# A transformer block with linear attention and routed experts: place directly behind choice, and routing steps later at the seam

### What does this kernel compute?

```python
x = x + attention(layernorm(x))          # CHUNK = 128, causal inside a sequence
x = x + ffn(layernorm(x))

# attention: q, k = elu(.) + 1
A = mask(qi @ ki.T)
out_i = (A @ vi + qi @ kv_sum) / (A.sum(-1) + qi @ key_sum + EPS)

# ffn
scores = softmax(xt @ gate_w.T)
idx = top_k(scores + gate_b, 2)          # the choice
routed = sum over the two chosen experts of scores[idx] * expert(xt)
shared = sh @ sw2.T + sb2
```

### What was edited?

In the loop, VectorE does `route_logits` ahead of `rsqrt`, and `route_place` directly behind `route_choice`, ahead of `residual` and `diagonal`. ScalarE does `route_exp` ahead of `feature_k`. TensorE does `place` ahead of `scores`. At the seam, TensorE does both halves of the last numerator together and each routing product behind one or more further unit products; ScalarE copies the last state ahead of the seed; VectorE does the last `route_place` behind `activate(1)` and `linear(2)`. `AHEAD` has an empty round, and the statistics of batches 11 to 15 come one or two rounds later.

```diff
--- before.py
+++ after.py
@@ -51,7 +51,7 @@
 BESIDE = [1, 2, 1, 2]
 
 
-AHEAD = [[0], [1], [2, 3, 4], [5, 6, 7], [8, 9, 10], [11, 12], [13], [14], [15]]
+AHEAD = [[0], [1], [2, 3, 4], [5, 6, 7], [8, 9, 10], [], [11], [12], [13], [14], [15]]
 
 YB, YB_OWN = 6, 4
 
@@ -570,11 +570,11 @@
                 feature_q(i)
                 if i >= 1:
                     seed_of(i + 1)
+                if i >= 3:
+                    route_exp(i - 3)
                 feature_k(i)
                 if i >= 1:
                     to_state(i - 1)
-                if i >= 3:
-                    route_exp(i - 3)
                 if i + 1 < NB:
                     norm1(i + 1)
                 to_v1(i)
@@ -586,8 +586,8 @@
                 if i >= 2:
                     to_ynT(i - 2)
 
+            to_state(NB - 1)
             seed_of(NB + 1)
-            to_state(NB - 1)
             route_exp(NB - 3)
             norm2(NB - 2)
             copy_h3(0, 0)
@@ -890,20 +890,20 @@
 
             for i in range(NB):
                 features_q(i)
+                if i >= 3:
+                    route_logits(i - 3)
                 if i >= 1:
                     rsqrt(i + 1)
-                if i >= 3:
-                    route_logits(i - 3)
                 features_k(i)
                 if i < 3:
                     norm_stats(i + 2, 0)
                 else:
                     route_choice(i - 3)
+                    route_place(i - 3)
                 if i >= 1:
                     residual(i - 1)
                 diagonal(i)
                 if i >= 3:
-                    route_place(i - 3)
                     norm_stats(i + 2, 0)
                 norm_stats(i + 2, 1)
                 if i >= NB - HELD + 3:
@@ -927,9 +927,9 @@
             route_choice(NB - 1)
             activate(0)
             gate(2)
-            route_place(NB - 1)
             activate(1)
             linear(2)
+            route_place(NB - 1)
             take_rows(0)
             activate(2)
             for u in range(3, NU):
@@ -1229,38 +1229,38 @@
                 else:
                     if i + 1 < NB:
                         turn_xn(i + 1)
+                    if i >= 3:
+                        place(i - 3)
                     scores(i)
-                if i >= 3:
-                    place(i - 3)
                 if i >= 2:
                     turn_yn(i - 2)
             sum_state(NB - 1)
 
             numerator(NB - 1, 0)
+            numerator(NB - 1, 1)
             logits(NB - 3)
-            numerator(NB - 1, 1)
             up(0, 0)
+            up(0, 1)
+            up(0, 2)
             turn_yn(NB - 2)
-            up(0, 1)
             place(NB - 3)
-            up(0, 2)
             up(0, 3)
+            up(1, 0)
             logits(NB - 2)
-            up(1, 0)
             up(1, 1)
             up(1, 2)
+            up(1, 3)
             turn_yn(NB - 1)
-            up(1, 3)
+            place(NB - 2)
             up(2, 0)
-            place(NB - 2)
             logits(NB - 1)
             up(2, 1)
             up(2, 2)
             up(2, 3)
-            place(NB - 1)
             turn_tile(3)
             pe.wait_ge(y_ready, NB)
             down(0)
+            place(NB - 1)
             down(1)
             for u in range(3, NU):
                 up(u, 0)
```

### What does the profiler show before the change?

One profiled execution on the slowest core, in us unless ns is written; L12 is line 12 of the kernel. 1 busy time (PEld: TensorE's weight loads), 2 busy tenths in 40 slices (PEclk: granted clock), 3 DMA queues, 4 the chain that ended last, 5 costly groups with the idle time before them and its releaser, 6 DMA issues.

```text
span 423.7 us, 8755 instructions
## 1 busy us (share of the span) xinstructions
PE 402.0 (95%) x2348; PEld 290.5 (69%) x2348; DVE 367.7 (87%) x1381; ACT 302.8 (71%) x706; POOL 265.8 (63%) x294
## 2 busy tenths in 40 slices
PE   7899899999999989799999999999999999999993
PEld 6578787789998884456565656677777868655551
DVE  5899999999999999889999877888787888888984
ACT  4779788899999945546777777778777787754311
POOL 4000677777777777777777777777777777773000
PEclk9999999999999999999999999999999999999998
DMA  7992129322223228743777768886778875114999
GB/s 224 307 247 43 62 71 178 101 84 77 75 78 106 77 77 242 214 142 113 196 214 200 203 186 279 282 266 195 264 228 278 285 244 199 47 54 151 416 378 271
DMA packets 61457, 77.93 MB, mean 184 GB/s; under 512 B 8928, under 2 KB 42592, under 8 KB 61408
## 3 DMA queue, kind: packets, MB, share of 16 engines
q1 hardware_dynamic: 52960, 59.92, 48.3%
q0 software_dynamic: 8448, 17.45, 11.8%
HBM read 50.45 MB, written 26.72 MB: 182 GB/s over the span
## 4 chain that ended last, share of the span: by engine, by line
PE 67%; DVE 23%; ACT 4%; issue 3%; DMA 1%; SPq 0%; DVEq 0%; ACTq 0%
PE bank L1184 31%; PE bank L1210 10%; PE bank L1179 8%; PE bank L1043 5%; DVE stats L635 4%; PE bank L1129 2%; DVE acc L682 2%; PE bank L1206 2%; DVE mv L642 2%; DVE arena L659 2%; PE bank L1097 1%; DVE r_idx L709 1%; DVE a_all L671 1%; PE bank L1160 1%; PE bank L1113 1%
## 5 line engine op out<-in xcount | busy, mean ns | idle before, releaser
L987 POOL DMA_INDIRECT res<-o_all,ids_of x136 | 134.0, 985 | 41.5 <-issue 40.6
L981 POOL DMA_INDIRECT disp<-ynb_all,slot x96 | 94.1, 981 | 67.6 <-DVE slot L741 39.4
L1184 PE MATMUL bank<-xT,wt 128*128 128x512 f32 x160 | 75.3, 593 | 0.0
L1184 PE MATMUL bank<-ynT,shared_w 128*128 128x512 f32 x128 | 59.4, 598 | 0.0
L558 ACT ACTIVATE o_all<-o_all,xg_all 128x128 f32<-128x128 f32 x136 | 43.2, 390 | 0.2
L1184 PEld LDWEIGHTS bank<-xT,wt 128*128 128x128 f32 x160 | 27.3, 191 | 19.1 <-issue 15.5
L981 POOL DMA_INDIRECT disp<-xg_all,slot x32 | 32.1, 1004 | 9.8 <-issue 9.8
L832 DVE SCALAR_TENSOR_TENSOR act<-lin,glu 128x512 f32<-128x512 f32 x50 | 35.1, 702 | 1.6
L1184 PEld LDWEIGHTS bank<-ynT,shared_w 128*128 128x128 f32 x128 | 22.8, 193 | 19.6 <-issue 19.1
L549 ACT ACTIVATE glu<-gate_act 128x512 f32<-128x512 f32 x50 | 31.3, 626 | 1.4 <-DVE gate_act L814 1.1
L543 ACT ACTIVATE xT<-bank 128x512 f32<-128x512 f32 x34 | 20.3, 598 | 15.5 <-PE bank L1043 15.0
(11 more groups left out here) (226 smaller groups left out, 988.2 us busy)
## 6 DMA issues: line engine op xcount, KB each, us to landing
wt<-wpack SPq DMA_DIRECT2D x20, 386.0 KB, 4.0
arena<-wpack SPq DMA_DIRECT2D x20, 386.0 KB, 4.5
xg_all<-disp SPq DMA_DIRECT2D x25, 260.0 KB, 4.2
ynb_all<-wpack SPq DMA_DIRECT2D x16, 386.0 KB
acc<-in_x SPq DMA_DIRECT2D x16, 256.0 KB, 5.6
arena<-res SPq DMA_DIRECT2D x8, 512.0 KB, 8.7
out<-acc SPq DMA_DIRECT2D x16, 256.0 KB, 4.2
ynb_all<-ynb_all SPq DMA_DIRECT2D x12, 256.0 KB, 2.7
```

What stands on the lines that cost most here:

```text
L981: pool.indirect_dma_start(out=disp, out_offset=bass.IndirectOffsetOnAxis(ap=slot[:, n, k, c:c + 1], axis=0), in_=ynb[b][:, k, c], in_offse ...
L987: pool.indirect_dma_start(out=res, out_offset=bass.IndirectOffsetOnAxis(ap=ids_of[:, j % 16, c:c + 1], axis=0), in_=o_sb[j % NO][:, c], in ...
L1184: pe.matmul(bank[k][:], w[:, k * P:(k + 1) * P], x, start=True, stop=True).then_inc(up_mm, 1)
```

### How fast was the old version?

| | |
|---|---|
| median of 3 runs | 427.42 us (425.14 to 428.3) |
| profiled execution | 425.45 us, span 423.7 us |
| busy, share of the span | PE 95%, DVE 87%, ACT 71%, POOL 63% |
| chain that ended last | PE 67%, DVE 23%, ACT 4% |
| q and k products of neighbouring batches on the chain | 118.47 and 127.25 us |
| the same further on: `r_idx` of the choice on the chain | 133.05, 142.20, 151.50, 160.52 us |
| one `route_logits`, from start to end | 122.01 to 122.41 us |
| `place` products behind `scores` | 117.70 to 117.97 us |
| first product of `scores` to the next q product | 116.14 to 118.30 us |

### What was predicted before the run?

TensorE was taken to set the loop's pace, VectorE and ScalarE close behind. From 427.4 us, adding 15.5 us for the loop and taking off 2 us at the seam gave 441 us, range 432 to 449.

### What happened to the run time?

Run time went up by 2.6%.

| | before | after |
|---|---|---|
| median | 426.49 us (425.14 to 428.3, 4 runs) | 437.96 us (437.7 to 438.23, 4 runs) |
| ratio, 95% interval | | 1.0262 (1.0228 to 1.0297) |
| span of the profiled execution | 423.7 us | 436.2 us |
| PE, DVE, ACT busy | 402.0, 367.7, 302.8 us | 408.4, 367.6, 302.8 us |
| q product to q product, four batches in mid-loop | 8.78 us | 10.10 us |

A forecast was written before the change was run, and what follows sets the result against it.

The forecast's parts named there:

- the scores would wait for the choice: TensorE in the loop: scores behind place start about 0.75 us later, 0.24 comes back, about 0.5 us a batch.
- the exponential ahead of the key feature would delay it: ScalarE in the loop: key feature at about 122.05 instead of 121.08, as the logits come late; 0.97 us a batch.
- this delay reaches TensorE only through choice and place: Loop: the later key feature makes choice, place and scores all slip another 0.97 us; no other route named.
- the strongest way to the other side: Exponential's wait hidden in slack, loop loses 0.5 us a batch (6.5), seam gives 6: 428 us; within 1% had chance 0.08.
- The loop: Thirteen routing batches at 1.5 us make 19 us, partly hidden where VectorE set the pace: taken as 15.5 us lost.
- The seam: From 160 to 182 us: units ahead of routing, last state before the seed, last place behind gates save perhaps 2 us.
- The units: Behind the seam: TensorE's alone, expected not to change.
- VectorE's slots ahead of the diagonal: VectorE in the loop: residual and diagonal behind place add a little for the next key product; no size given.

### Why was the prediction right, and which step of it was not?

The forecast was 441 us from 427.4 (432 to 449, slower). The measured time is 437.96 us, a ratio of 1.0262 (1.0228 to 1.0297).

**The cause.** The slower time comes from the loop, where the new program order makes TensorE wait. In mid-loop one batch took 8.78 us before and takes 10.10 us after. In TensorE's program the place products now stand ahead of the scores, and they can't start until VectorE has ended the choice, which the exponential ahead of the key feature makes later. TensorE stands idle 0.69 us a batch there, where it had no such wait; by the starts of the products the scores come 8.03 us behind the batch's q product, its first, and not 6.62 us. With the place move undone on both engines, and all else as in the change, the kernel took 431.23 us and a batch 9.35 us; with the exponential alone moved back behind the key feature it took 428.86 us and 9.24 us; with both back 426.93 us and 8.78 us. Only the kernels without the exponential moved lie within the noise of the kernel before (1.0026, 0.9996 to 1.0056, and 0.9982, 0.9951 to 1.0014): that place ahead costs time by itself is read from the traces, not from the totals.

**That the scores would wait for the choice, about 0.5 us a batch: right, by two parts that were both too large.** Place ahead with the exponential in its old position costs 9.24 - 8.78 = 0.46 us. The prediction had the scores 0.75 us later and 0.24 us of it given back behind them; they were 0.53 us later, and 0.09 us came back. It took the length of the place products' rows for their price, but the scores start 0.14 us behind the first of them. TensorE runs its products in program order, so the five small products of place, when they aren't ready, hold up the eight of the scores, which are. The Trainium skill (page "TensorE: Matmul & The Clock Gate", Part 2, "Step-by-step: what each phase is for") says that only weight loads are pulled ahead and that "the MATMULs themselves stay in program order"; the trace agrees, with the scores' first product behind place, in mid-loop at 136.13 after 135.99.

**That the exponential ahead of the key feature would delay it by 0.97 us: right in kind, a little too large.** With place ahead, the exponential in front makes the batch 10.10 - 9.24 = 0.86 us longer, and VectorE's key feature starts 4.83 us behind the q product and not 3.96 us. ScalarE waits 0.66 us for the logits there, and the exponential takes 0.23 us.

**That this delay reaches TensorE only through choice and place: wrong.** That was the route given for it in the prediction (key feature, choice, place, scores), and the strongest way to the other side took the wait as one that slack might hide. Without place in the chain the exponential still costs 9.35 - 8.78 = 0.57 us a batch. Its second route is ScalarE's own program: the copy of the state and the norm of the next batch stand behind the key feature, and TensorE's numerator and transposes wait for them (0.3 us each in their weight loads; 0.22 and 0.35 us by the products' starts). ScalarE was busy 33.76 of 35.11 us there before, so a wait in the middle of its program isn't hidden. The two routes don't add up: with both moves the choice comes last, and the price is 0.46 + 0.86 = 1.32 us, not 0.46 + 0.57. Alone the moves delay the last q product by 5.1 and 6.9 us (149.99 and 151.85 against 144.91), together by 13.8.

**The sum.** The loop was taken at 15.5 us: the last q product starts 13.8 us later and the last scores 15.95. A batch lost 1.32 us and not 1.5 in mid-loop, and those in which VectorE set the pace about 0.9 (9.7 us became 10.6); that the loop's total still comes out so near is in part luck, as the last batch lost another 2.2 us, in front of its place products. The seam, where the last routing overlaps the first units, was taken at 2 us: it gave 2.26 us from the last scores on. The seam's order and the rounds alone give 1.13 of it. The rest comes with TensorE's place ahead of the last scores, and is only work that moved: from the last q product on the change gains 0.08 us. Run alone, the seam's order and the rounds are a ratio of 0.9982 (0.9951 to 1.0014), no difference that was measured. The units, the blocks of expert work behind the seam, were taken as unchanged: 219.24 us in both. The end behind them, 1.2 us shorter in this trace, was in no term; and the sum started from 427.4 us, where the median before is 426.49 us.

**That VectorE's slots ahead of the diagonal hold up the next k product a little: they do, but in mid-loop it costs nothing.** The product behind the k product starts 1.94 us behind the q product and not 1.72 us. With the slots alone back behind the diagonal this went away, but the batch took 10.12 us, the same, and the kernel 437.25 us, as TensorE waits for the choice all the same.

### What carries over to other kernels?

When the engine that sets the pace runs a fixed order, look at each instruction that is moved forward and ask when its input is ready; if that is later than the start of what it now stands in front of, the difference is paid every iteration, however short the instruction is (here 0.14 us of place products held up 1.6 us of ready ones). Ask the same of the engines just below it: with ScalarE at 96% of the stretch a wait of 0.4 us in mid-program was paid too, through two instructions farther down that the main engine needs. Earlier in the program isn't earlier in time, and a step with an iteration to spare belongs where its input has long been ready.

### What did the runs show of the hardware that was not expected?

Four maximum operations on VectorE took 0.37 us from the first start to the last end; with four more of them in a row what followed moved by 0.28 us only. One such operation has a row of 0.15 us, but the next starts about 0.07 us behind it, so the price of more of the same is less than the group's duration. And with these four more in the kernel before, VectorE, busy 32.91 of 35.11 us in four batches there, couldn't take the 0.28 us without 0.25 us on the period: its 6% of idle time were no room. A row of TensorE, too, ends behind the start of the next (a q product has 1.02 us, and the next product starts 0.87 us behind it), so in the changed kernel the idle time of 0.70 us a batch understated a loss of 1.32 us.
